# A decoder layer on one core: where the down weights are split into two parts

## The chip, the core and the metric

The kernel runs on one core of a Trainium2 chip. A core has TensorE (matmuls and transposes, into the eight banks of PSUM), VectorE, ScalarE, GpSimd and SyncE, each with its own queue of instructions. Engines wait for one another on semaphores. In the rows they are PE (PEld for its weight loads), DVE, ACT, POOL and SP. The metric is the device time of one execution in microseconds, the median of the runs shown. TensorE's clock has two levels, 1.2 and 2.4 GHz; the profile tells which was granted.

## The reference

One decoder layer on x of 16 batches x 128 tokens x 512 features, all in float32:

```python
x = x + self_attention(layernorm(x))       # 16 heads of 32, rotary, causal
x = x + cross_attention(layernorm(x), ctx) # 32 query heads on 8 key heads of 16
x = x + ffn(layernorm(x))

def ffn(z):                                # weights in 4 bits with scales
    gate_up = einsum('bsh,oh->bso', z, dequant(gate_up_packed, gate_up_scales))
    gate, up = gate_up[..., :1408], gate_up[..., 1408:]
    y = einsum('bsi,hi->bsh', silu(gate) * up, dequant(down_packed, down_scales))
    return y / sqrt(mean(y * y) + 1e-6)
```

## The kernel before

Many products are computed in two parts: a value is rounded to a narrow format (its high part), and the remainder (its low part) is kept beside it. The product then takes three matmuls, high x high, high x low and low x high.

**Turns.** The attention part runs 19 turns. In turn t four blocks are at work: the projections of block t, the self scores and values of block a = t - 1, the cross projections and scores of c = t - 2, the cross values of d = t - 3. Each engine has a function that writes its instructions of one turn in a fixed order: `pe_turn`, `dve_turn`, `act_turn`, `pool_turn`, `sp_turn`. Nothing else sets the order. Turns 0 to 3 and 15 to 18 are written out; turns 4 to 14 are one loop of eleven passes. In turns 0 to 3, 15 and 16 the 4-bit weights are unpacked, and the last piece of w_down is complete in turn 16. Turns 16 to 18 have no new block, and there the first eight blocks of the FFN's normalised input are prepared (`extra_z`, up to three per turn, zs[0] to zs[2]).

The names in the steps below: `project(part, bank, (k,), name)` is a quarter of the q, k or v projection (part 0, 1, 2), three matmuls (L384 to L386). `pe_weights(part)` transposes a third of the raw weights in turn 0 (L355); `act_weights` and `dve_weights` make w_high and w_low of them. `self_scores(j)` is a block of scores whose maximum VectorE takes (L733). q's bias is added by VectorE (L709, qk), the rotation is `cosines` (VectorE) and `sines` (GpSimd, by_sin, L989). `low_part("q")` on GpSimd makes q's low part (L985), `x_all += att2` adds the cross attention of block d to x (L1021). VectorE's z is the normalised input of the next block (L663) or of the cross block c (L777); its rstd comes from GpSimd (L695). `cross_max` (L741) is the maximum of the cross scores.

**FFN.** Four groups of four blocks (512 tokens) follow, behind a point where all engines meet. A group runs over eleven tiles of 128 hidden units. TensorE makes eight units a tile (g0, u0, ... g3, u3, two matmuls each), ScalarE takes g0, u0 and u3 with their scales (L1330), VectorE adds the other five (L1290). Then GpSimd adds up_last to up (L1410), ScalarE takes Silu (L1335), GpSimd multiplies both to h (L1393), ScalarE copies h to h_high (L1325), GpSimd subtracts to h_low (L1398). In GpSimd's queue tile n holds h_low of tile n - 2, h of tile n - 1 and up of tile n. ScalarE's first copy of tile n waits for h of tile n - 2:

```python
act.wait_ge(*h_pool.after(at - 2, "h"))   # act_turn_ffn, tile()
scaled(n, it, "g0", gate[:, slot, :])
scaled(n, it, "u0", up[:, slot, :])
...
hidden_high(*before(n, it, 2), slot)      # waits for the same h, writes h_high
silu(*before(n, it, 1), 1 - slot)
```

The down product of a group runs in TensorE's queue of the next group (`pe_down`), and needs w_down in two parts, wd_high and wd_low. Both are made in group 0, one tile of each per tile of the group: ScalarE's copy (L1349) and GpSimd's subtraction (L1415).

## Time and profile before

| | |
|---|---|
| median of 3 runs | 794.63 us (794.54 to 794.95) |
| profiled execution | 796.07 us, of which 793.9 are its span |
| granted TensorE clock, mean | 0.972 of full |
| PE busy | 715.5 us, 90% |
| DVE, ACT, POOL busy | 560.6, 456.9, 373.6 us |
| attention turns 0 to 15, 16 to 18 | to 414.6 us, to 488.2 us |
| FFN group 0, groups 1 to 3 and the end | to 539.4 us, to 793.9 us |

Starts in the rows are microseconds from the first instruction. The length of a TensorE row includes the depth of the array, so rows overlap; the distance from start to start is what a matmul costs in a sequence. In square brackets stands how long the engine sat idle before the row, and what ended it.

### The profile page before, as it was taken

The page shows a single profiled execution, that of the slowest core. Times are in us where ns is not written, and L with a number is a line of the kernel's source. Part 1 is how long each engine was busy: PE and PEld are TensorE (multiplying, and loading weights), DVE is VectorE, ACT ScalarE, POOL GpSimd, SP SyncE. Part 2 cuts the span into 40 slices and gives each one's busy share as a digit, 9 for nine tenths or more (in the row PEclk, how much of TensorE's full clock was granted, in tenths as well). Part 3 has the DMA queues.
Part 4 walks back from the last instruction along what each step waited for, and adds up shares of the span by engine and source line. Part 5 has one row for each costly group of instructions (what it writes and reads, how often), then busy time and mean ns, then how long its engine had stood idle before and what let it go on. Part 6 is the DMA issues. An engine that isn't in the chain of part 4 may idle for free. (4 is left out here: it accounts for less than half of the span.)

```text
span 793.9 us, 16421 instructions
## 1 busy us (share of the span) xinstructions
PE 715.5 (90%) x5774; PEld 412.0 (52%) x5774; DVE 560.6 (71%) x932; ACT 456.9 (58%) x740; POOL 373.6 (47%) x389
## 2 busy tenths in 40 slices
PE   5788999999999999999997646998999989999997
PEld 4454565555555555555564322224555545555575
DVE  4878988888888888888888555765765666655631
ACT  5555775666656666566677425765445554555540
POOL 0333354434444344443442312997655665656641
PEclk9998999999999999999999768999999999999999
DMA  9600000000000000000000000000000000000111
GB/s 295 215 12 11 2 8 1 1 1 0 1 0 1 1 0 1 0 1 1 1 2 2 2 0 1 1 1 1 1 0 1 1 0 28 27 0 1 47 73 41
DMA packets 17337, 15.54 MB, mean 20 GB/s; under 512 B 10751, under 2 KB 11018, under 8 KB 17294
## 3 DMA queue, kind: packets, MB, share of 16 engines
q1 hardware_dynamic: 15710, 11.84, 4.8%
q10 hardware_dynamic: 1584, 3.15, 1.1%
q8 instruction: 25, 0.41, 0.2%
q14 instruction: 18, 0.15, 0.1%
HBM read 10.59 MB, written 4.19 MB: 19 GB/s over the span
## 5 line engine op out<-in xcount | busy, mean ns | idle before, releaser
L1290 DVE SCALAR_TENSOR_TENSOR gate<-bank,s_gu,gate 128x512 f32<-128x512 f32 x132 | 98.9, 749 | 88.4 <-PE bank L1252 76.6
L1251 PE MATMUL bank<-w_high,v_gu 128*128 128x512 f16 x352 | 136.0, 386 | 10.8 <-DVE w_low L690 4.4
L1252 PE MATMUL bank<-w_low,v_gu 128*128 128x512 f16 x352 | 134.1, 381 | 0.0
L741 DVE TENSOR_REDUCE xneg_max<-bank 128x8 f32<-128x1024 f32 x64 | 77.9, 1218 | 20.4 <-PE bank L429 20.2
L876 ACT ACTIVATE xprob<-bank 128x1024 f32<-128x1024 f32 x64 | 65.6, 1025 | 31.7 <-PE bank L436 31.5
L1330 ACT ACTIVATE up_last<-bank,s_gu 128x512 f32<-128x512 f32 x44 | 30.3, 689 | 91.7 <-PE bank L1252 91.7
L1410 POOL TENSOR_TENSOR up_last<-up,up_last 128x512 f32<-128x512 f32 x44 | 56.9, 1294 | 54.4 <-ACT up_last L1330 54.4
L1251 PEld LDWEIGHTS bank<-w_high,v_gu 128*128 128x128 f16 x352 | 34.1, 97 | 92.5 <-DVE gate L1290 25.3
L1216 PE MATMUL bank<-wd_high,h_high 128*128 128x512 f32 x132 | 75.9, 575 | 2.6 <-DVE gate L1290 2.6
L989 POOL TENSOR_TENSOR by_sin<-qk,cst 128x256 f32<-128x256 f32 x64 | 51.7, 828 | 55.2 <-DVE qk L709 55.2
L384 PE MATMUL bank<-w_high,z_high 128*128 128x512 f16 x192 | 74.2, 387 | 3.3 <-DVE w_low L371 2.4
L386 PE MATMUL bank<-w_high,z_low 128*128 128x512 f16 x192 | 73.7, 384 | 0.0
L385 PE MATMUL bank<-w_low,z_high 128*128 128x512 f16 x192 | 73.6, 384 | 0.0
L1398 POOL TENSOR_TENSOR h_low<-h,h_high 128x512 fp32r<-128x512 f32 x44 | 56.7, 1288 | 29.1 <-ACT h_high L1325 29.0
L695 POOL TENSOR_TENSOR rstd<-var,neg_half 128x1 f32<-128x1 f32 x40 | 23.3, 583 | 97.6 <-DVE var L647 57.9
L1290 DVE SCALAR_TENSOR_TENSOR up<-bank,s_gu,up 128x512 f32<-128x512 f32 x88 | 65.3, 742 | 0.0
L733 DVE TENSOR_REDUCE neg_max<-bank 128x4 f32<-128x512 f32 x64 | 43.5, 688 | 21.3 <-PE bank L400 20.4
L1393 POOL TENSOR_TENSOR h<-gate,up_last 128x512 f32<-128x512 f32 x44 | 56.6, 1287 | 0.6 <-ACT gate L1335 0.6
L1218 PE MATMUL bank<-wd_high,h_low 128*128 128x512 f32 x132 | 52.7, 399 | 0.0
L1217 PE MATMUL bank<-wd_low,h_high 128*128 128x512 f32 x132 | 52.2, 395 | 0.0
L871 ACT ACTIVATE prob<-bank 128x512 f32<-128x512 f32 x64 | 37.9, 598 | 17.1 <-PE bank L408 17.1
L1330 ACT ACTIVATE gate<-bank,s_gu 128x512 f32<-128x512 f32 x44 | 30.3, 688 | 28.0 <-PE bank L1252 14.0
(152 smaller groups left out, 1608.2 us busy)
## 6 DMA issues: line engine op xcount, KB each, us to landing
out<-ctx_all SPq DMA_DIRECT2D x16, 256.0 KB, 2.0
x_all<-in_x SPq DMA_DIRECT2D x1, 3584.0 KB, 14.2
raw_w<-in_L_attn_Wqkv_w ACTq DMA_DIRECT2D x3, 1024.0 KB, 10.2
bias<-in_L_attn_Wqkv_b SPq DMA_DIRECT2D x1, 768.0 KB, 10.0
words<-in_L_ffn_gate_up_packed SPq DMA_DIRECT2D x11, 64.0 KB, 3.0
x_all<-in_x SPq DMA_DIRECT2D x1, 512.0 KB, 9.0
xq_stack<-xmax_rows SPq DMA_DIRECT2D x32, 4.0 KB, 1.7
words<-in_L_ffn_down_packed SPq DMA_DIRECT2D x11, 32.0 KB, 3.4
```

The lines of the kernel that those rows point to most:

```text
L384: nc.tensor.matmul(bank[:], z1_high[:, k, :], w_high[:, k, cols], start=(k == 0), stop=False)
L385: nc.tensor.matmul(bank[:], z1_high[:, k, :], w_low[:, k, cols], start=False, stop=False)
L386: last = nc.tensor.matmul(bank[:], z1_low[:, k, :], w_high[:, k, cols], start=False, stop=(k == KD - 1))
L741: nc.vector.tensor_reduce(xneg_max[:].rearrange("p (u h) -> p u h", u=2)[:, :, XG * j:XG * (j + 1)], x01[:].rearrange("p (u g k) -> p u g ...
L876: nc.scalar.activation(xprob[:, j::4].rearrange("p u g q -> p u (g q)"), x01[:].rearrange("p (u n) -> p u n", u=2), ACT.Exp).then_inc(a4_a ...
L1216: nc.tensor.matmul(banks[b_y + c][:], h_high[:, i, tokens], wd_high[:, i, :], start=(i == 0), stop=False)
L1251: nc.tensor.matmul(unit_bank(n, m)[:], values, z_high[:, n % 2, g, :], start=True, stop=False)
L1252: nc.tensor.matmul(unit_bank(n, m)[:], values, z_low[:, n % 2, g, :], start=False, stop=True).then_inc(t_pe.sem, 1)
L1290: nc.vector.scalar_tensor_tensor(acc[:, slot, :], unit_bank(n, m)[:], s_gu[:, w * IT:(w + 1) * IT, :][:, it, g:g + 1], acc[:, slot, :], AL ...
L1330: nc.scalar.activation(acc, unit_bank(n, m)[:], ACT.Copy, scale=s_gu[:, (m % 2) * IT:(m % 2 + 1) * IT, :][:, it, m // 2:m // 2 + 1]).then_ ...
L1398: nc.gpsimd.tensor_tensor(h_low[:, it, :], h[:, slot, :], h_high[:, it, :], ALU.subtract).then_inc(l_pool.sem, 1)
L1410: nc.gpsimd.tensor_tensor(up_last[:, slot, :], up[:, slot, :], up_last[:, slot, :], ALU.add).then_inc(t_pool.sem, 1)
```

## The change

The split of the down weights leaves group 0. Its eleven copies and eleven subtractions now stand in turns 17 (tiles 0 to 5) and 18 (tiles 6 to 10), at six places of `act_turn` and six of `pool_turn`. `wd_high` lies in the memory of self-attention buffers (z1_high to k_stack) that have their last use in turn 16; for this they are allocated first. `wd_low` lies where w_down does, as before. In `act_turn` four waits in turn 17 guard the reuse.

Besides this the order inside the turns changes at several places, on TensorE, VectorE, ScalarE and GpSimd. All turns with a block t, a or d are touched, not only the last two:

```diff
+        z1_high = sb("z1_high", [P, KD, P], F16, tmp)
+        z1_low = sb("z1_low", [P, KD, P], F16, tmp)
+        qk = sb("qk", [P, NH, 2, HALF], F32, tmp)
+        by_sin = sb("by_sin", [P, NH, 2, HALF], F32, tmp)
+        rot = sb("rot", [P, NH, HD], F32, tmp)
+        q16 = sb("q16", [P, NH, 3, HD], F16, tmp)
+        k16 = sb("k16", [P, NH, 3, HD], F16, tmp)
+        q_stack = sb("q_stack", [3 * HD + 1, NH, P], F16, tmp)
+        k_stack = sb("k_stack", [3 * HD + 1, NH, P], F16, tmp)
         raw_w = instead("raw_w", [P, 12, D], F32)
         xprob = sb("xprob", [P, XKV, XG, P], F32, tmp)
         prob = sb("prob", [P, 4, 4, P], F32, tmp)
...
         z1 = sb("z1", [P, D], F32, tmp)
-        z1_high = sb("z1_high", [P, KD, P], F16, tmp)
...
-        k_stack = sb("k_stack", [3 * HD + 1, NH, P], F16, tmp)
...
         tmp.close()
         down.close()
+        parts = ExitStack()
+        wd_low = sb("wd_low", [P, IT, D], F32R, parts)
+        wd_high = sb("wd_high", [P, IT, D], F32R, parts)
 
...
+        p_act = Steps(sem("down_parts_act"), "high", ahead=0)
+        p_pool = Steps(sem("down_parts_pool"), "low", ahead=0)
         shift_row = Steps(sem("shift_row"), "self", unit=16)
...
+
+        def part_tile(t, i):
+
+            it = (t - NB - 1) * 6 + i if isinstance(t, int) and t > NB else IT
+            return it if it < IT else None
 
         def exists(b):
             return not isinstance(b, int) or 0 <= b < NB
...
             if first(t):
                 pe_weights(pe, 0)
-                pe_weights(pe, 1)
             if exists(d):
                 pe.wait_ge(*a3_dve.after(d, "m3"))
                 pe.wait_ge(*(unpacked(t - 1, "gu") if batch(t - 1) is not None else a3_act.after(d, "ks")))
                 nc.tensor.transpose(t1[0:2 * NH, 0:P], xneg_max[:], ident).then_inc(a4_pe.sem, 1)
+            if first(t):
+                pe_weights(pe, 1)
             if exists(t):
                 pe.wait_ge(*ln_dve.after(t, "z"))
                 if first(t):
...
                 stacks(k16, 0, s1_16)
-            if first(t):
-                pe_weights(pe, 2)
             if exists(t):
...
                 cross_scores_t(2)
-            project(0, q0, (3,), "q")
-            if exists(a):
-                pe.wait_ge(*a2_dve.after(a, "m1"))
-                self_scores(3)
             if exists(t):
                 pe.wait_ge(*a1_dve.after(t, "low"))
                 pe.wait_ge(*(w_dve.after(0, "w7") if first(t) else last_user((a2_dve, t - 2, "att"), (a1_dve, t - 1, "bk"))))
             project(1, q1, (0,))
+            if first(t):
+                pe_weights(pe, 2)
+            if exists(a):
+                pe.wait_ge(*a2_dve.after(a, "m1"))
+                self_scores(3)
+            project(0, q0, (3,), "q")
             if exists(d):
...
-            if exists(c):
-                pe.wait_ge(*a3_dve.after(c, "m2"))
-                cross_scores(3)
             if zs[2] is not None:
                 pe.wait_ge(*l_dve.after(zs[2] - 1, "low"))
                 pe_transposed(pe, zs[2], z1, q0)
+            if exists(c):
+                pe.wait_ge(*a3_dve.after(c, "m2"))
+                cross_scores(3)
+            project(2, q0, (3,), "v")
+            if exists(a):
+                pe.wait_ge(*a2_act.after(a, "den"))
+                nc.tensor.transpose(t0[:, 0:P], den_t[:], ident).then_inc(a2_pe.sem, 1)
+            if isinstance(t, int) and t == FIRST - 1 and batch(t) is not None:
+                pe.wait_ge(*unpacked(t, "gu"))
             if exists(a):
                 pe.wait_ge(*a2_act.after(a, "o"))
                 for j in range(4):
                     last = nc.tensor.transpose(q1[:, j * P:(j + 1) * P], o_t[:, j, :], ident)
                 last.then_inc(a2_pe.sem, 1)
-                pe.wait_ge(*a2_act.after(a, "den"))
-                nc.tensor.transpose(t0[:, 0:P], den_t[:], ident).then_inc(a2_pe.sem, 1)
-            project(2, q0, (3,), "v")
-            if isinstance(t, int) and t == FIRST - 1 and batch(t) is not None:
-                pe.wait_ge(*unpacked(t, "gu"))
 
         def dve_stats(dve, b, steps, st, mv, var, times=1.0):
 
...
                 cosines(0, "q")
+            if zs[0] is not None:
+                dve_low(dve, zs[0], q0)
             if exists(t + 1):
                 if isinstance(t, int) and t + 1 == X_FIRST:
                     dve.wait_ge(loaded["x"], 16)
                 dve_stats(dve, t + 1, ln_dve, st1, mv1, var1)
-            if zs[0] is not None:
-                dve_low(dve, zs[0], q0)
+            if zs[1] is not None:
+                next_z1(zs[1])
             if exists(t - 4):
                 dve.wait_ge(*a4_pool.after(t - 4, "x"))
                 nc.vector.bn_stats(stf[:, t - 4, :], x_all[:, t - 4, :]).then_inc(f_dve.sem, 1)
-            if zs[1] is not None:
-                next_z1(zs[1])
...
+            if part_tile(t, 0) is not None:
+                if t == NB + 1:
+                    act.wait_ge(*a1_pe.after(NB - 1, "v"))
+                    act.wait_ge(*a1_pool.after(NB - 1, "lk"))
+                    act.wait_ge(*a2_pe.after(NB - 1, "ks1"))
+                    act.wait_ge(*a2_pe.after(NB - 1, "st3"))
+                nc.scalar.copy(wd_high[:, part_tile(t, 0), :], w_down[:, part_tile(t, 0), :]).then_inc(p_act.sem, 1)
             if first(t):
                 act_weights(act, 0)
+                act_weights(act, 1)
+            if part_tile(t, 1) is not None:
+                nc.scalar.copy(wd_high[:, part_tile(t, 1), :], w_down[:, part_tile(t, 1), :]).then_inc(p_act.sem, 1)
             if exists(d):
                 act.wait_ge(*shift_rows.after(d - 1, "cross1"))
                 act.wait_ge(*a4_pe.after(d, "max"))
                 nc.scalar.copy(xmax_rows[:], t1[0:2 * NH, 0:P]).then_inc(a4_act.sem, 1)
-            if first(t):
-                act_weights(act, 1)
             if exists(t):
                 act.wait_ge(*a1_pe.after(t - 1, "v"))
                 act.wait_ge(*a1_pe.after(t, "zt"))
                 nc.scalar.copy(z1_high[:].rearrange("p k q -> p (k q)"), t0[:]).then_inc(a1_act.sem, 1)
+            if part_tile(t, 2) is not None:
+                nc.scalar.copy(wd_high[:, part_tile(t, 2), :], w_down[:, part_tile(t, 2), :]).then_inc(p_act.sem, 1)
+            if first(t):
+                act_weights(act, 2)
...
                 nc.scalar.copy(max_rows[:], t0[0:NH, 0:P]).then_inc(a2_act.sem, 1)
+            if part_tile(t, 4) is not None:
+                nc.scalar.copy(wd_high[:, part_tile(t, 4), :], w_down[:, part_tile(t, 4), :]).then_inc(p_act.sem, 1)
             if has_tile(t, 1):
...
+            if part_tile(t, 0) is not None:
+                pool.wait_ge(*p_act.after(part_tile(t, 0), "high"))
+                nc.gpsimd.tensor_tensor(wd_low[:, part_tile(t, 0), :], w_down[:, part_tile(t, 0), :], wd_high[:, part_tile(t, 0), :],
+                                        ALU.subtract).then_inc(p_pool.sem, 1)
+            if exists(c):
+                pool_rstd(pool, c, a3_dve, a3_pool, rstd2, var2)
+            if part_tile(t, 1) is not None:
+                pool.wait_ge(*p_act.after(part_tile(t, 1), "high"))
+                nc.gpsimd.tensor_tensor(wd_low[:, part_tile(t, 1), :], w_down[:, part_tile(t, 1), :], wd_high[:, part_tile(t, 1), :],
+                                        ALU.subtract).then_inc(p_pool.sem, 1)
             if exists(d):
                 pool.wait_ge(*a4_pe.after(d - 1, "pv"))
                 nc.gpsimd.tensor_copy(xv[:, :, 0, :], ctx_all[:, d, :].rearrange("p (j d) -> p j d", j=XKV)).then_inc(a4_pool.sem, 1)
             if exists(c):
-                pool_rstd(pool, c, a3_dve, a3_pool, rstd2, var2)
                 pool.wait_ge(*a3_act.after(c, "hq"))
                 nc.gpsimd.tensor_tensor(xq16[:, :, 1, :], z2[:], xq16[:, :, 0, :], ALU.subtract).then_inc(a3_pool.sem, 1)
...
             if exists(t):
                 pool.wait_ge(*a1_dve.after(t, "bq"))
                 sines(0)
             if zs[1] is not None:
                 pool_rstd(pool, zs[1], n_dve, n_pool, rstd1, var1)
+            if exists(t + 1):
+                pool_rstd(pool, t + 1, ln_dve, ln_pool, rstd1, var1)
             if zs[2] is not None:
                 pool_rstd(pool, zs[2], n_dve, n_pool, rstd1, var1)
-            if exists(t + 1):
-                pool_rstd(pool, t + 1, ln_dve, ln_pool, rstd1, var1)
-            if exists(t):
-                low_part("q", q16, 1)
...
             if exists(d):
                 pool.wait_ge(*a4_dve.after(d, "att"))
                 nc.gpsimd.tensor_tensor(x_all[:, d, :], x_all[:, d, :], att2[:].rearrange("p u j g d -> p (u j g d)"), ALU.add).then_inc(a4_pool.sem, 1)
-            if exists(t):
+            if part_tile(t, 5) is not None:
+                pool.wait_ge(*p_act.after(part_tile(t, 5), "high"))
+                nc.gpsimd.tensor_tensor(wd_low[:, part_tile(t, 5), :], w_down[:, part_tile(t, 5), :], wd_high[:, part_tile(t, 5), :],
+                                        ALU.subtract).then_inc(p_pool.sem, 1)
+            if exists(t):
+                low_part("q", q16, 1)
                 pool.wait_ge(*a1_dve.after(t, "rq"))
                 pool.wait_ge(*a1_dve.after(t, "bk"))
                 sines(1)
...
                 pe.wait_ge(*l_pool.after(n * IT + i, "low"))
-                pe.wait_ge(*s_pool.after(i, "low"))
             if i == 0:
...
                     silu(*before(n, it, 1), 1 - slot)
-                if n == 0:
-                    nc.scalar.copy(wd_high[:, it, :], w_down[:, it, :]).then_inc(s_act.sem, 1)
                 if n and it == IT - 1:
...
                     pool_inverse(pool, n - 2)
-                if n == 0:
-                    pool.wait_ge(*s_act.after(it, "high"))
-                    nc.gpsimd.tensor_tensor(wd_low[:, it, :], w_down[:, it, :], wd_high[:, it, :], ALU.subtract).then_inc(s_pool.sem, 1)
```

Left out are the same move for tiles 2 to 5 of a turn on GpSimd and tiles 3 and 5 on ScalarE, and the places where only the order of the three FFN inputs (zs) moves.

The order of the instructions shows three places. GpSimd in FFN group 0, the rows of one tile in the middle of the group, before:

```order
L1398 TENSOR_TENSOR h_low<-h,h_high 128x512
L1393 TENSOR_TENSOR h<-gate,up_last 128x512
L1410 TENSOR_TENSOR up_last<-up,up_last 128x512
L1415 TENSOR_TENSOR wd_low<-w_down,wd_high 128x512
L1398 TENSOR_TENSOR h_low<-h,h_high 128x512
```

and in the changed kernel:

```order
L1444 TENSOR_TENSOR h_low<-h,h_high 128x512
L1439 TENSOR_TENSOR h<-gate,up_last 128x512
L1456 TENSOR_TENSOR up_last<-up,up_last 128x512
L1444 TENSOR_TENSOR h_low<-h,h_high 128x512
L1439 TENSOR_TENSOR h<-gate,up_last 128x512
```

One of four operations of a tile is gone. GpSimd in turn 3, in the order that the looping turns have too (xq is the cross query's low part, q and k are the low parts of the self query and key), before:

```order
L1007 TENSOR_TENSOR xq<-z,xq 128x32x16
L989 TENSOR_TENSOR by_sin<-qk,cst 128x16x16 x2
L695 TENSOR_TENSOR rstd<-var,neg_half 128x1
L985 TENSOR_TENSOR q<-rot,q 128x16x32
L1021 TENSOR_TENSOR x_all<-x_all,att 128x512
L989 TENSOR_TENSOR by_sin<-qk,cst 128x16x16 x2
L985 TENSOR_TENSOR k<-rot,k 128x16x32
```

and in the changed kernel:

```order
L1044 TENSOR_TENSOR xq<-z,xq 128x32x16
L1017 TENSOR_TENSOR by_sin<-qk,cst 128x16x16 x2
L707 TENSOR_TENSOR rstd<-var,neg_half 128x1
L1068 TENSOR_TENSOR x_all<-x_all,att 128x512
L1013 TENSOR_TENSOR q<-rot,q 128x16x32
L1017 TENSOR_TENSOR by_sin<-qk,cst 128x16x16 x2
L1013 TENSOR_TENSOR k<-rot,k 128x16x32
```

The addition of block d and q's low part have changed places. TensorE in turn 0 (raw_w: transposes of the third third of the weights; bank2 gathers q, bank3 k), before:

```order
L477 MATMUL bank0<-cst,z1 128x128 x4
L355 MATMUL bank4<-cst,raw_w 128x128 x4
L355 MATMUL bank5<-cst,raw_w 128x128 x4
L355 MATMUL bank67<-cst,raw_w 128x128 x8
L384 MATMUL bank2<-w_high,z1_high 128x512
L385 MATMUL bank2<-w_low,z1_high 128x512
L386 MATMUL bank2<-w_high,z1_low 128x512
```

and in the changed kernel, where three quarters of q (bank2) follow z1 directly:

```order
L394 MATMUL bank3<-w_high,z1_high 128x512
L395 MATMUL bank3<-w_low,z1_high 128x512
L396 MATMUL bank3<-w_high,z1_low 128x512
L365 MATMUL bank4<-cst,raw_w 128x128 x4
L365 MATMUL bank5<-cst,raw_w 128x128 x4
L365 MATMUL bank67<-cst,raw_w 128x128 x8
L394 MATMUL bank2<-w_high,z1_high 128x512
L395 MATMUL bank2<-w_low,z1_high 128x512
L396 MATMUL bank2<-w_high,z1_low 128x512
```

The transposes stand between three quarters of q and its last quarter.

## Rows read from the trace of the kernel before

**Rows 1.** Busy time of each engine by stretch (stretch, length; busy and count; clock, DMA).
```profile
414.60:488.20 73.60, 41.98 (x390) 23.04 (x389) 43.38 (x89) 33.66 (x51) 17.32 (x23) 0.79 0.01 1
488.20:539.40 51.20, 44.91 (x176) 13.52 (x177) 36.63 (x55) 36.77 (x64) 46.12 (x38) 1.00 0.00 1
```

**Rows 2.** Timeline, GpSimd in group 0: start, length, engine, line, operation, [idle before <-releaser].
```profile
495.78 1.27 POOL L1393 TENSOR_TENSOR h<-gate,up_last 128x512 f32<-128x512 f32 x1 [0.60 <-ACT gate L1335]
...
505.63 1.28 POOL L1393 TENSOR_TENSOR h<-gate,up_last 128x512 f32<-128x512 f32 x1
...
508.08 1.29 POOL L1415 TENSOR_TENSOR wd_low<-w_down,wd_high 128x512 fp32r<-128x512 f32 x1
509.32 1.28 POOL L1398 TENSOR_TENSOR h_low<-h,h_high 128x512 fp32r<-128x512 f32 x1
510.55 1.27 POOL L1393 TENSOR_TENSOR h<-gate,up_last 128x512 f32<-128x512 f32 x1
```

**Rows 3.** Timeline, ScalarE in the same tile of group 0.
```profile
506.94 0.69 ACT L1330 ACTIVATE gate<-bank,s_gu 128x512 f32<-128x512 f32 x1 [1.52 <-POOL h L1393]
507.53 0.68 ACT L1330 ACTIVATE up<-bank,s_gu 128x512 f32<-128x512 f32 x1
508.10 0.62 ACT L1325 CAST h_high<-h 128x512 fp32r<-128x512 f32 x1
```

**Rows 4.** Timeline, VectorE and ScalarE in turn 17.
```profile
447.16 0.55 DVE L777 TENSOR_SCALAR z<-x_all,mv,rstd 128x512 f32<-128x512 f32 x1 [0.77 <-POOL rstd L695]
...
448.27 1.04 ACT L913 CAST xq<-z 128x1024 f16<-128x1024 f32 x1
```

**Rows 5.** Timeline, TensorE and VectorE in turn 0.
```profile
16.39 2.36 PE L355 MATMUL bank<-cst,raw_w 128*128 128x128 f32 x16
18.70 0.39 PE L384 MATMUL bank<-w_high,z_high 128*128 128x512 f16 x1
...
21.08 0.38 PE L386 MATMUL bank<-w_high,z_low 128*128 128x512 f16 x1
...
23.45 0.68 DVE L709 SCALAR_TENSOR_TENSOR qk<-bank,bias 128x512 f32<-128x512 f32 x1
```

**Rows 6.** Timeline, one looping turn: VectorE, GpSimd, TensorE.
```profile
203.28 0.76 DVE L819 TENSOR_TENSOR att<-bank,inv 128x256 f32<-128x256 f32 x2
...
206.40 0.96 DVE L663 TENSOR_SCALAR z<-x_all,mv,rstd 128x512 f32 x1
...
221.28 0.69 DVE L733 TENSOR_REDUCE neg_max<-bank 128x4 f32<-128x512 f32 x1 [0.82 <-PE bank L400]
...
204.71 1.16 POOL L985 TENSOR_TENSOR q<-rot,q 128x512 f16<-128x512 f32 x1 [3.20 <-ACT q L954]
205.82 1.26 POOL L1021 TENSOR_TENSOR x_all<-x_all,att 128x512 f32 x1
...
208.64 0.40 PE L429 MATMUL bank<-xk_stack,xq_stack 64*128 64x128 f16 x8 [0.35 <-DVE xneg_max L741]
```

**Rows 7.** Part 5 of the page, by_sin on GpSimd (busy, mean ns | idle before).
```profile
L989 POOL TENSOR_TENSOR by_sin<-qk,cst 128x256 f32<-128x256 f32 x64 | 51.7, 828 | 55.2 <-DVE qk L709 55.2
```

**Rows 8.** Line L663, VectorE's z: ns min/median/max, first and last start.
```profile
L663 DVE TENSOR_SCALAR z<-x_all,mv,rstd x24: 534/965/1652, 15.1 to 481.8; 128x512 f32<-128x512 f32 x13, 128x512 f32 x11
```

**Rows 9.** Timeline, turn 3: VectorE and GpSimd.
```profile
106.50 1.65 DVE L663 TENSOR_SCALAR z<-x_all,mv,rstd 128x512 f32<-128x512 f32 x1
...
106.60 1.28 POOL L1021 TENSOR_TENSOR x_all<-x_all,att 128x512 f32<-128x512 f32 x1
```

**Rows 10.** Timeline, TensorE at the start of groups 0 and 1.
```profile
488.27 0.38 PE L1251 MATMUL bank<-w_high,v_gu 128*128 128x512 f16 x1 [2.82 <-ACTq L108]
...
539.43 0.47 PE L1216 MATMUL bank<-wd_high,h_high 128*128 128x512 f32 x1 [2.65 <-DVE gate L1290]
```

**Rows 11.** Busy time and granted clock (PEclk) after these two waits.
```profile
488.27:492.00 3.73, 3.73 (x18) 1.72 (x19) 2.23 (x4) 1.85 (x4) 0.00 (x0) 1.00 0.00 0
540.80:544.40 3.60, 3.60 (x11) 1.93 (x9) 0.70 (x1) 2.30 (x4) 3.60 (x4) 0.53 0.01 2
```

More of the change, by code:

```diff
@@ L513, in pe_turn @@
             project(0, q0, (1,))
+            project(0, q0, (2,))
             if zs[0] is not None:
@@ L622, in pe_turn @@
                 last.then_inc(a2_pe.sem, 1)
+            if zs[2] is not None:
+                pe.wait_ge(*l_dve.after(zs[2] - 1, "low"))
+                pe_transposed(pe, zs[2], z1, q0)
             if exists(c):
@@ L901, in act_turn @@
                 k_copy(0, s1_16)
-            if first(t):
-                act_weights(act, 2)
+            if part_tile(t, 3) is not None:
+                nc.scalar.copy(wd_high[:, part_tile(t, 3), :], w_down[:, part_tile(t, 3), :]).then_inc(p_act.sem, 1)
             if exists(d):
@@ L954, in act_turn @@
                 nc.scalar.copy(q16[:, :, 0::2, :], bc(rot[:], 2, 2)).then_inc(a1_act.sem, 1)
+            if part_tile(t, 5) is not None:
+                nc.scalar.copy(wd_high[:, part_tile(t, 5), :], w_down[:, part_tile(t, 5), :]).then_inc(p_act.sem, 1)
             if exists(a):
@@ L1162, in decoder_layer @@
         l_pool = Steps(sem("hidden_low"), "low")
-        s_act = Steps(sem("down_parts_act"), "high", ahead=0)
-        s_pool = Steps(sem("down_parts_pool"), "low", ahead=0)
         d_pe = Steps(sem("down_pe"), "y0 y1 y2 y3", ahead=IT)
```

45 lines of the change are left out of this document (23 added, 22 removed).

## The prediction

> **What bounds the kernel now.** I read the page's slices first, then busy time by stretch, then the rows of each engine where the program changes stage. Three stages matter. In the attention turns (46 to 414.6 us) TensorE is the limit, with a few short gaps. In the last three turns (414.6 to 488.2) no engine is: TensorE is busy 42 of 73.6 us, ScalarE 33.7, GpSimd 17.3, and the time is a chain that hops between engines [rows 1]. In FFN group 0 (488.2 to 539.4) GpSimd is busy 46.1 of 51.2 us, VectorE and ScalarE under 37 [rows 1]. There the rows of GpSimd show four operations of a tile back to back (h, up_last, wd_low, h_low) and the next h 4.92 us after the last one (505.63 to 510.55) [rows 2]. After group 0 TensorE is the limit again.
>
> **Group 0.** The change takes out wd_high (ScalarE) and wd_low (GpSimd) of eleven tiles. It would be wrong to subtract wd_low's 1.29 us from each tile: another loop stands right behind. ScalarE's gate copy of tile n+2 waits for h of tile n (505.63 to 506.94, 1.31 us); up follows 0.59 later, the copy h_high 0.57 after that and lasts 0.62 [rows 2, 3]. GpSimd's h_low waits for that copy (0.03 to 0.1 us to be seen, I take 0.07), and the next h stands 1.23 behind h_low (509.32 to 510.55) [rows 2]. So 1.31 + 0.59 + 0.57 + 0.69 + 1.23 = 4.39 us per tile instead of 4.92. Without wd_low GpSimd would sit idle for some 0.7 us in front of each h_low. up_last fits between h and h_low. VectorE needs 36.6/11 = 3.3 us a tile, ScalarE 3.3 before its copy goes [rows 1], so neither is next. The first h (495.78) stands behind the first Silu, whose chain holds no split that anything waits for [rows 2], so it stays. The gate of the last tile (10) waits for h of tile 8: eight periods, 8 x 0.53 = **-4.2 us**. Bounds: -0 (something I don't see holds the tile at 4.92) and 11 x 1.23 = -13.5.
>
> **The split in turns 17 and 18.** Added: six copies of about 0.6 us (as h_high [rows 3]) and six subtractions of 1.29 [rows 2] in turn 17, five of each in turn 18; 6.7 us for ScalarE and 14.2 for GpSimd, which are idle 40 and 56 us of the last three turns [rows 1]. They stand in the queues at places where the engine waits for others, so I cost them at nothing but for one: z of the last cross block (VectorE, 447.16, 0.55 us) follows a GpSimd rstd, and now a wd_low starts right behind that rstd. VectorE's z waits while GpSimd runs such an operation (see below), so it would end near 447.1 + 1.27 + 0.28 = 448.6 instead of 447.71; the ScalarE cast that reads it starts at 448.27 [rows 4]. **+0.3**, bounds 0 and +2 (a second and third stall of that kind).
>
> **Turn 0.** TensorE's 16 transposes of the v weights (16.39 to 18.70, 2.31 us) stood ahead of the projections, while z_low was awaited. Now they stand behind three quarters of q and the first quarter of k. q's last matmul ended at 21.08 + 0.38 = 21.46; it is pushed back by three matmuls (0.65; eleven steps take 2.38 from 18.70 to 21.08, so 0.22 each) and the transposes, to 24.42. VectorE took q at 23.45, so some 0.97 us is uncovered [rows 5]. That row has no idle time ahead of it, VectorE came straight from other work, so what it loses there I count as lost. The transposes were themselves held up before, so 0.6 is the other end; I take **+0.8**.
>
> **The looping turns.** Three moves touch every turn. First, q's last quarter changes places with k's first, with a score block between them. The work is the same. Behind the score block VectorE's fourth max takes 0.69 us (221.28) [rows 6]; q's last quarter now ends 0.65 us after that block, so q is there when VectorE is: nothing. Were that cover gone, a turn would lose up to 0.65. Second, v's last quarter goes ahead of the two transposes of the attention output; TensorE has the same work and VectorE takes v last anyway: nothing.
>
> Third, on GpSimd x_all += att2 goes ahead of q's low part. Here VectorE's z (206.40) lies in the way. It lasts 0.96 us where its shortest case is 0.53 [rows 8], and ends 0.28 us after x_all's end at 205.82 + 1.26 = 207.08: VectorE waits until GpSimd's operation is over. TensorE then waits 0.35 us for the max behind z (208.64) [rows 6]. After the change x_all can start when att2 is there, at 203.28 + 0.76 + about 0.1 = 204.1 to 204.2; q's low part (1.16) follows, and by_sin starts near 206.5. So z arrives at a seam between two GpSimd operations. In turn 3 it arrived 0.10 us before such a seam (106.50, x_all at 106.60) and had to wait x_all out, 1.65 us [rows 9]. If z gets through, it ends at 206.93 and up to 0.35 us per turn is gained; if by_sin's first half (0.83 [rows 7]) goes first, it ends near 207.6 and a turn loses about 0.25. Eleven passes: -3.9 to +2.7. The rows of before let it fall either way, so I take **0** and keep both ends. The Trainium skill ("SBUF — State Buffer", Who interferes with whom) says that whichever of VectorE and GpSimd starts first keeps the shared port for its whole instruction. [rows 6, 9] agree with that; by it z waits out q's low part in any case, and the sum stays the same until the seam is decided.
>
> In turn 3 itself x_all (1.28) no longer stands where z waits, by_sin's half (0.83) does: z and the max behind it come 0.45 earlier. Bounds 0 and -0.45; I take **-0.4**.
>
> **TensorE's clock.** Before group 1 TensorE idles 2.65 us (539.43), and from 540.8 to 544.4 the granted clock is 0.53 [rows 10, 11], near the lower level of 1.2 GHz. That costs 3.6 x 0.47 = 1.7 us. After the change the idle shrinks by one period's saving to about 2.1. But 2.82 us of idle ahead of 488.27 was followed by a clock of 1.00 [rows 10, 11], so the two rows disagree on when it falls. Bounds 0 and -1.7; I take half, **-0.8**.
>
> **Sum.** -4.2 + 0.3 + 0.8 + 0 - 0.4 - 0.8 = -4.3 us. The profiled execution took 796.07 us (793.9 of span and 2.2 around it), so 791.8 by itself. It is 1.4 above the median of the runs, 794.63; the same difference on the median gives **790.3 us**.
>
> **Rivals.**
> - The seam is lost in every looping turn. For: turn 3 lost at 0.10 us. Against: in the old looping turn z did get in between two GpSimd operations (x_all and by_sin) once it had waited. 790.3 + 2.7 = 793.0.
> - Slower: z waits for both halves of by_sin. It then ends near 206.5 + 1.66 + 0.28 = 208.4 instead of 207.36, and TensorE waits 1.05 us more in each of eleven passes, 11.6 us: 801.9. It decides from 0.4 us per pass on (4.3/11). For: z waited out a whole 1.28 us operation in turn 3. Against: it has never waited past a second one; the old z got in right behind x_all.
> - Group 0 doesn't speed up: a tile stays at 4.92 because ScalarE or TensorE's banks pace it. Against: nothing on TensorE or VectorE ends within 1 us of h. Then 0.3 + 0.8 - 0.4 = +0.7 and no clock gain: 795.3.
> - GpSimd alone paces group 0 with three operations, 3.69 us a tile, because h_high is ready earlier than I think. 8 x 1.23 = -9.8 instead of -4.2: 784.7. Against: the order of ScalarE's queue (gate, up, h_high) behind the wait for h is fixed.
>
> **Chances.** Forecast 0.65, seam lost 0.18, slower rival 0.06, group 0 unchanged 0.05, GpSimd alone 0.06. A measurement of this kernel tells 0.2% (1.6 us) from no change, so faster means under 793.0. The forecast's own range, 786.8 to 793.2, comes from the seam (-3.9, here cut to -2.7) and the clock (-0.8) below, and from the seam (+2.0) and the clock (+0.8) above; that lets out the last three cases and a sliver of the second. Faster: nearly all of the forecast, half of the seam's case, all of the last: 0.62 + 0.12 + 0.06 = 0.80. Within: 0.03 + 0.06 + 0.03 = 0.12. Slower: 0.08.
>
> **What would show it.** In group 0: h to h near 4.4 us with GpSimd idle ahead of h_low, released by h_high; 3.7 or 4.9 would refute that step. At the start of group 1: TensorE's idle near 2.1 us. In turn 0: q taken by VectorE near 24.3. In the loop: a period of 24.8 us less 0.35 to plus 0.25; z's length tells who won the seam. In turns 17 and 18: wd_low under waits, z near 447 stretched to about 1.4 us, and the end of the last turn at most 2 us later than the end of the one before it has moved. The prediction is wrong if the looping period moves by over 0.4 us, or if a wd_low or wd_high stands in the chain of waits in the last turns.

## The result and the profile after

The changed kernel takes 791.74 us (median of 17 runs, 786.41 to 793.47), the kernel before 794.79 us beside it (17 runs, 791.55 to 797.63): the medians lie 3.05 us apart. Taken over all runs (means 790.9 and 795.1) the ratio is 0.9947 with an interval of 0.9931 to 0.9964, some 4.2 us. A second set gave 791.50 us and 0.9951 (0.9936 to 0.9966). The forecast was 790.3 us, 4.3 us less. The sum came out; several of its terms did not, and they made up for each other.

The profiled execution took 790.93 us, a span of 788.8 against 793.9. Where its 5.1 us came from, by rows at which both kernels can be compared (us):

| from – to | before | after | difference | forecast |
|---|---|---|---|---|
| start – cross block's z of turn 2 | 62.56 | 62.96 | +0.40 | +0.8 |
| – the same z of turn 4 (turns 2, 3) | 56.08 | 55.49 | -0.59 | -0.4 |
| – turn 14 (ten looping passes) | 248.01 | 246.66 | -1.35 | 0 |
| – turn 15 | 26.03 | 24.71 | -1.32 | 0 |
| – first FFN product (turns 15 to 18) | 95.59 | 95.61 | +0.02 | +0.3 |
| – first h (the opening of group 0) | 7.51 | 9.19 | +1.68 | 0 |
| – first product of group 1 | 43.65 | 39.43 | -4.22 | -4.2 |
| – end | 254.47 | 254.75 | +0.28 | -0.8 |

**Group 0.** Timeline of GpSimd in group 0 (start, length, engine, line, operation, [idle before <-releaser]):

```profile
502.18 1.27 POOL L1444 TENSOR_TENSOR h_low<-h,h_high 128x512 fp32r<-128x512 f32 x1 [0.65 <-ACT h_high L1373]
503.41 1.27 POOL L1439 TENSOR_TENSOR h<-gate,up_last 128x512 f32<-128x512 f32 x1
504.64 1.27 POOL L1456 TENSOR_TENSOR up_last<-up,up_last 128x512 f32<-128x512 f32 x1
506.56 1.28 POOL L1444 TENSOR_TENSOR h_low<-h,h_high 128x512 fp32r<-128x512 f32 x1 [0.66 <-ACT h_high L1373]
507.80 1.27 POOL L1439 TENSOR_TENSOR h<-gate,up_last 128x512 f32<-128x512 f32 x1
```

and of ScalarE beside it:

```profile
504.71 0.69 ACT L1378 ACTIVATE gate<-bank,s_gu 128x512 f32<-128x512 f32 x1 [1.50 <-POOL h L1439]
505.30 0.68 ACT L1378 ACTIVATE up<-bank,s_gu 128x512 f32<-128x512 f32 x1
505.87 0.62 ACT L1373 CAST h_high<-h 128x512 fp32r<-128x512 f32 x1
```

h stands 4.39 us behind h (503.41 to 507.80), where it was 4.92 [rows 2]. wd_low's place is now idle time of 0.65 us, and what ends it is ScalarE's h_high, the third in its queue behind the wait for h: the loop that the forecast summed. The stretches, against [rows 1] (stretch, length, busy time of PE, PEld, DVE, ACT, POOL with counts, granted clock, DMA):

```profile
411.66:485.43 73.77, 42.02 (x390) 23.01 (x391) 44.96 (x88) 39.39 (x62) 31.36 (x34) 0.79 0.01 1
485.43:534.05 48.62, 45.33 (x176) 14.19 (x177) 36.94 (x55) 31.53 (x53) 34.78 (x28) 0.96 0.00 1
486.00:490.00 4.00, 4.00 (x13) 1.49 (x11) 2.56 (x4) 1.27 (x2) 0.00 (x0) 0.57 0.00 0
534.00:538.00 4.00, 3.95 (x10) 2.11 (x10) 1.22 (x2) 1.49 (x3) 2.62 (x3) 0.57 0.00 0
```

GpSimd's eleven subtractions moved from the second stretch (46.1 to 34.8 us busy) into the first (17.3 to 31.4), which grew by no more than 0.2 us. But both group starts are now at a clock near the lower level (0.57); before, that of group 0 was at 1.00 [rows 11].

**The opening of group 0.** Timeline, TensorE and GpSimd:

```profile
485.43 0.38 PE L1299 MATMUL bank<-w_high,v_gu 128*128 128x512 f16 x1 [2.92 <-ACTq L108]
494.62 1.28 POOL L1439 TENSOR_TENSOR h<-gate,up_last 128x512 f32<-128x512 f32 x1 [1.82 <-ACT gate L1383]
534.05 0.53 PE L1264 MATMUL bank<-wd_high,h_high 128*128 128x512 f32 x1 [2.12 <-DVE gate L1338]
```

The first h comes 9.19 us after the first product, not 7.51 [rows 2, 10]. The idle time ahead of group 1 shrank as forecast (2.65 to 2.12 us), and the clock fell all the same. Its length does not decide that: see e13.

**The looping turn**, against [rows 6]: GpSimd, VectorE and TensorE.

```profile
203.63 1.27 POOL L1068 TENSOR_TENSOR x_all<-x_all,att 128x512 f32 x1 [3.24 <-DVE att L833]
204.86 1.15 POOL L1013 TENSOR_TENSOR q<-rot,q 128x512 f16<-128x512 f32 x1
205.80 0.54 DVE L675 TENSOR_SCALAR z<-x_all,mv,rstd 128x512 f32 x1
205.97 1.64 POOL L1017 TENSOR_TENSOR by_sin<-qk,cst 128x256 f32<-128x256 f32 x2
207.91 0.40 PE L439 MATMUL bank<-xk_stack,xq_stack 64*128 64x128 f16 x8 [0.22 <-DVE xneg_max L753]
```

z won the seam: it starts 0.17 us ahead of by_sin and takes 0.54 us instead of 0.96. TensorE's wait fell from 0.35 to 0.22, and a pass takes 24.67 us instead of 24.80.

**Turn 0**, against [rows 5] (two lines of TensorE, one of VectorE):

```profile
18.11 0.39 PE L394 MATMUL bank<-w_high,z_high 128*128 128x512 f16 x1 [2.33 <-DVE z_low L770]
22.39 1.80 PE L365 MATMUL bank<-cst,raw_w 128*128 128x128 f32 x15
...
24.99 0.69 DVE L721 SCALAR_TENSOR_TENSOR qk<-bank,bias 128x512 f32<-128x512 f32 x1 [2.04 <-PE bank L396]
```

The transposes that used to fill the wait for z_low are gone from there, TensorE idles 2.33 us, and q is taken 7.62 us after z_low (17.37) instead of 5.49 (17.96 to 23.45).

**Turn 17**, against [rows 4]:

```profile
443.89 1.27 POOL L1037 TENSOR_TENSOR wd_low<-w_down,wd_high 128x512 fp32r<-128x512 f32 x1
444.06 1.38 DVE L789 TENSOR_SCALAR z<-x_all,mv,rstd 128x512 f32<-128x512 f32 x1 [0.77 <-POOL rstd L707]
...
445.47 1.04 ACT L937 CAST xq<-z 128x1024 f16<-128x1024 f32 x1 [0.56 <-DVE z L789]
```

z waits out wd_low and ends 0.28 us behind it, as forecast.

### The profile page after: what moved, and what is told of

Read it like the earlier page. It is cut to its first block and busy times, and to the rows that moved or that the text cites. A ratio compares the mean times of both kernels' runs of the same rounds, so it can differ in the third digit from the quotient of the medians.

```text
span 788.8 us, 16394 instructions
## 1 busy us (share of the span) xinstructions
PE 716.8 (91%) x5774; PEld 413.6 (52%) x5774; DVE 553.6 (70%) x932; ACT 457.2 (58%) x740; POOL 380.3 (48%) x389
## 5 line engine op out<-in xcount | busy, mean ns | idle before, releaser
L1017 POOL TENSOR_TENSOR by_sin<-qk,cst 128x256 f32<-128x256 f32 x64 | 56.8, 908 | 59.1 <-DVE qk L721 59.1
L1013 POOL TENSOR_TENSOR k<-rot,k 128x512 f16<-128x512 f32 x16 | 18.6, 1161 | 61.8 <-ACT k L1004 61.8
## 6 DMA issues: line engine op xcount, KB each, us to landing
raw_w<-in_L_attn_Wqkv_w ACTq DMA_DIRECT2D x3, 1024.0 KB, 10.5
bias<-in_L_attn_Wqkv_b SPq DMA_DIRECT2D x1, 768.0 KB, 10.5
```

## The experiments

Theory: the terms add up, and each belongs to its own edit. The rivals: the split needs the new order; the order is neutral; the clock takes back what an edit wins.

### e1_split_only: the split without the new order

```diff
 (the kernel before)
+ wd_high / wd_low pieces in turns 17 and 18, memory of dead buffers
- wd_high / wd_low in FFN group 0
```

> The kernel before with the split alone moved into turns 17 and 18 (and the memory that this needs); every other order is that of before. Theory A, the parts of the change add up: group 0 has a product h every 4.39 us instead of 4.92, so 8 x 0.53 = 4.2 us go, the looping turns stay at 24.80 us each, and turns 17 and 18 pay 0.2 to 1.0 us for five GpSimd operations of 1.23 us each; the total is 3.2 to 4.0 us under before, or 1.5 to 2.3 us under it if group 0 opens at the lower clock as it did in the changed kernel. Rival B, the split pays only with the new order: without it the subtractions hold up z of the last turns or x_all, turns 17 and 18 grow by 2.5 us or more, and the total is within 1.5 us of before.

794.14 us, 0.9988 (0.9975 to 1.0001). Group 0 has its 4.39 us, the loop its 24.82, but from turn 17's z to the first FFN product it takes 42.71 us instead of 41.11. ScalarE in turn 18:

```profile
469.11 0.62 ACT L896 CAST wd_high<-w_down 128x512 fp32r<-128x512 f32 x1
469.63 0.62 ACT L900 CAST wd_high<-w_down 128x512 fp32r<-128x512 f32 x1
470.15 0.25 ACT L904 CAST xmax_rows<-bank 32x128 f16<-32x128 f32 x1
...
472.74 0.60 PE L446 MATMUL bank<-xq_stack,xk_stack 64*128 64x512 f16 x2 [3.47 <-DMA xq_stack<-xmax_rows]
```

Two pieces of the split stand ahead of the small copy that feeds a row transfer, and it starts 0.71 us later than before (469.44); TensorE waits 3.47 us for the transfer instead of 2.69. In the changed kernel the transposes of the FFN's z come earlier (464.15 on ScalarE), the two pieces fall into idle time, and that wait is 2.69 again. The other 0.9 us is turn 18's last transposes, at half rate here (1.97 us against 1.09). The opening took 8.86 us. So theory A has the right gain and too small a cost; B has the place. That the order of the transposes alone mends it was read from the rows, not tried.

### e2_order_only: the new order without the split

```diff
 (the changed kernel)
- wd_high / wd_low pieces in turns 17 and 18
+ wd_high / wd_low in FFN group 0, as before
```

> The changed kernel with the split back in FFN group 0; the new order of the turns alone is left. Theory A: the looping turns take 24.67 us (eleven passes give 1.5 us), group 0 has 4.92 us between products, turn 0 hands q over 1 to 2 us late and turns 1 to 3 give most of that back; the total is 0.5 to 1.5 us under before. Rival B, the order is neutral and only makes room for the split: looping turns of 24.67 us but a total within 0.5 us of before, since turn 0 takes what they give.

794.75 us, 0.9990 (0.9975 to 1.0005). Looping turns of 24.67 us; the first FFN product at 485.80, 2.5 us sooner than before; group 0 back at 4.92. But the opening takes 10.42 us. The order wins 2.5 us up to the FFN and the opening gives 2.9 back in this trace: between A and B. From turn 17's z to the first FFN product it is 41.38 us, and 41.37 with the split: in the new order no cost of the split shows in these turns. The same stretch takes 40.37 to 41.48 us in the other traces that have the split in this order and no filler, so a cost of some tenths could hide there.

### e3_turn0_old: turn 0's weights where they were

```diff
 (the changed kernel, PE; the ScalarE and VectorE parts likewise)
+    pe_weights(pe, 1)          ahead of the transposes of turn 0
+    pe_weights(pe, 2)          ahead of q's projection
-    pe_weights(pe, 1), pe_weights(pe, 2) in their new places
```

> The changed kernel with the weight work of turn 0 (transposes, ScalarE and VectorE parts) where the kernel before had it. Theory A, the lateness of turn 0 is a price of the order: q of turn 0 is ready 0.8 to 2.1 us sooner and the total falls by as much, to 789.6 to 791.0 us where the changed kernel has 791.7. Rival B, a stretch at the lower clock falls somewhere in turns 0 and 1 in either order: turn 0 is sooner, turn 1 is later by the same 1.3 to 2 us, and the total is within 0.5 us of the changed kernel.

789.31 us, 0.9925 (0.9900 to 0.9951). The total points to A, but its interval overlaps that of the changed kernel; the rows decide. The edit takes back a VectorE step too, `dve_weights(2)`, which the change had put ahead of the division of the cross attention. z_low and q on VectorE in this kernel, then in e6 below, the changed kernel again:

```profile
18.63 0.69 DVE L769 TENSOR_TENSOR z_low<-bank,z_high 128x512 f16<-128x512 f32 x1
24.13 0.68 DVE L720 SCALAR_TENSOR_TENSOR qk<-bank,bias 128x512 f32<-128x512 f32 x1
```

```profile
18.23 0.69 DVE L770 TENSOR_TENSOR z_low<-bank,z_high 128x512 f16<-128x512 f32 x1
24.18 0.69 DVE L721 SCALAR_TENSOR_TENSOR qk<-bank,bias 128x512 f32<-128x512 f32 x1 [0.36 <-PE bank L396]
```

5.50 us against 5.95. In all seven traces with the old order of turn 0 (before, e1, e3, e10 to e13) it is 5.49 or 5.50; with the new one 5.93 to 5.95 in four and 7.62 in three, those three at half rate. From z_low to the z of turn 2 the old order takes 43.9 to 45.2 us and the new one 45.6 to 47.3, 1.3 us more in the mean. Part of this is the clock: of the traces in which it falls twice on that way, the three with the old order take 45.2 us and the six with the new one 45.6 to 46.1, 0.6 us more.

### e5_h_high_first: h rounded first in group 0

```diff
                 act.wait_ge(*h_pool.after(at - 2, "h"))
+                if not n and before(n, it, 2)[0] >= 0:
+                    hidden_high(*before(n, it, 2), slot)
                 scaled(n, it, "g0", gate[:, slot, :])
                 scaled(n, it, "u0", up[:, slot, :])
```

> The changed kernel with one move: in FFN group 0 ScalarE rounds h (0.6 us) before it scales the two first products of the tile (0.6 us each), not behind them. Theory A, group 0 is paced by the loop product h, gate, up, rounded h, h_low, product h (4.39 us): taking gate and up out of it leaves GpSimd's own 3.7 us or the path through silu of 3.8 to 3.9 us, so a product comes every 3.7 to 3.9 us and 8 x 0.5 to 0.7 = 4 to 5.5 us go: 786.2 to 787.7 us. Rival B, something else sets the 4.39 us (VectorE's sums or TensorE's products, that also wait for gate): the period stays within 0.1 us of 4.39 and the total within 0.8 us of the changed kernel.

787.54 us, 0.9905 (0.9882 to 0.9928). Nine periods take 36.25 us, 4.03 each (3.73 to 4.27), not 4.39. ScalarE, then GpSimd:

```profile
510.23 0.62 ACT L1373 CAST h_high<-h 128x512 fp32r<-128x512 f32 x1 [1.23 <-POOL h L1441]
510.75 0.68 ACT L1378 ACTIVATE gate<-bank,s_gu 128x512 f32<-128x512 f32 x1
...
511.53 1.27 POOL L1446 TENSOR_TENSOR h_low<-h,h_high 128x512 fp32r<-128x512 f32 x1
512.76 1.27 POOL L1441 TENSOR_TENSOR h<-gate,up_last 128x512 f32<-128x512 f32 x1
514.41 1.27 POOL L1458 TENSOR_TENSOR up_last<-up,up_last 128x512 f32<-128x512 f32 x1 [0.38 <-DVE up L1338]
```

The loop through ScalarE did set the 4.39. Without it h_low no longer waits; GpSimd is busy 33.6 of 36.25 us and now waits now and then for VectorE's last sum, so the mean period stays above GpSimd's own 3.7 and a little above A's 3.9. The nine periods give 3.3 us; at the first product of group 1 2.3 of them are left (37.14 us from the first h, where the changed kernel takes 39.43).

### e12_before_h_first: the same move in the kernel before

```diff
 (the kernel before, the same two places in act_turn_ffn)
```

> The kernel before, where group 0 still splits the down weights, with h rounded ahead of gate and up in group 0. Theory A, there GpSimd's own four operations (4 x 1.23 us = 4.92 us a tile) set the period, not the loop through ScalarE: the period stays at 4.9 us and the total within 0.8 us of before. Rival B, the loop through ScalarE sets it there too (by the sum of the loop 0.57 us less a tile): a period of 4.4 us and 4 us less.

795.43 us, 1.0005 (0.9991 to 1.0019): A. ScalarE, then GpSimd:

```profile
507.02 0.62 ACT L1325 CAST h_high<-h 128x512 fp32r<-128x512 f32 x1 [1.53 <-POOL h L1395]
...
508.11 1.29 POOL L1417 TENSOR_TENSOR wd_low<-w_down,wd_high 128x512 fp32r<-128x512 f32 x1
509.34 1.29 POOL L1400 TENSOR_TENSOR h_low<-h,h_high 128x512 fp32r<-128x512 f32 x1
510.57 1.29 POOL L1395 TENSOR_TENSOR h<-gate,up_last 128x512 f32<-128x512 f32 x1
```

h_high ends 1.1 us sooner than before (507.64, 508.72 by [rows 3]) and nothing moves: four GpSimd operations back to back, 4.91 us. So the same edit is worth nothing while GpSimd is full, and 3.3 us over nine periods after the split has left.

### e9_pool_old: GpSimd's old order in the turns

```diff
+            if exists(t):
+                low_part("q", q16, 1)
             if exists(d):
                 ... x_all += att2
             if exists(t):
-                low_part("q", q16, 1)
```

> The changed kernel with GpSimd's old order in the turns: the low part of q ahead of the sum into x_all. Theory A, the seam of the looping turn is decided by which of the two stands first: the next z meets by_sin again, takes 0.96 us instead of 0.54, and a pass takes 24.80 us instead of 24.67, 1.5 us more over eleven passes. Rival B, the 0.13 us a pass come of the new order of TensorE and VectorE: the pass stays at 24.67 us and the total within 0.4 us of the changed kernel.

793.00 us, 0.9974 (0.9948 to 0.9999); a pass takes 24.82 us: A. GpSimd and VectorE at the seam:

```profile
207.66 1.27 POOL L1070 TENSOR_TENSOR x_all<-x_all,att 128x512 f32 x1
208.24 0.98 DVE L675 TENSOR_SCALAR z<-x_all,mv,rstd 128x512 f32 x1
208.90 1.59 POOL L1017 TENSOR_TENSOR by_sin<-qk,cst 128x256 f32<-128x256 f32 x2
```

z waits out x_all again (207.66 + 1.27 = 208.93, z ends 0.29 later). The moved x_all alone makes the 0.15 us of a pass. Turn 3 shows it too: from the z of turn 3 to that of turn 4, 27.66 us here and 27.67 before, 27.12 with the new order.

### e6_after_again: the changed kernel once more

```diff
 (no edit)
```

> The changed kernel once more, as the measure for the others of this set and for a second trace of it. Theory A, what the traces showed of the order is fixed by the program: looping turns of 24.67 us, no wait for the row transfer in turn 15, group 0 with 4.39 us between products, and an opening of group 0 of 8.8 to 10.4 us from its first product on TensorE to the first h, at the lower clock; only turns 0 to 3 move by up to 1.7 us with the clock. Rival B, the opening too is a matter of the run: 7.5 us at full clock this time, and the total 1.5 us or more under 791.7.

791.50 us; loop 24.67, turn 15 24.71, group 0 4.37 to 4.39, the opening 10.45 us at half rate: A.

### e13_before_again: the kernel before once more

```diff
 (no edit)
```

> The kernel before once more, for a second trace of it: which of the differences between the two first traces belong to the change. Theory A, two of them belong to the execution that was traced: the 7.5 us opening of group 0 at full clock and the 1.3 us wait for the row transfer in turn 15, since two kernels with the order of before or nearly so opened in 8.9 and 9.2 us and one of them had no such wait; then this trace opens in 8.8 to 10.5 us and turn 15 takes 24.85 us between its z and the one ahead, not 26.03. Rival B, they belong to the kernel: 7.5 us and 26.0 us again, and the change really lost 1.7 us at the opening and really won 1.2 us in turn 15. The time is within 0.2% of before in either case.

794.24 us, 0.9995 (0.9966 to 1.0024). First FFN product and first h:

```profile
487.19 0.38 PE L1251 MATMUL bank<-w_high,v_gu 128*128 128x512 f16 x1 [2.83 <-ACTq L108]
...
494.71 1.28 POOL L1393 TENSOR_TENSOR h<-gate,up_last 128x512 f32<-128x512 f32 x1 [0.59 <-ACT gate L1335]
```

7.52 us, so B for these two traces: the kernel before opens group 0 at full clock in both, the other eight kernels without fillers take 8.8 to 10.5 us (nine traces). Yet e12, which differs from before only behind this point, opened in 9.20. That the loss of 1.7 to 2.9 us comes with the changed kernel is therefore likely (all eight traces with a part of the change, one of three without), but not shown, nor what brings it. It comes in two ways: in five of the nine traces (the changed kernel's first, e3, e9, e10, e12) the clock falls 0.6 to 1.3 us behind the first product, in four (e1, e2, e5, e6) it had been at the lower level since the last turns.

At group 1 this trace differs from the first one of the same program (TensorE, then the stretch behind):

```profile
538.39 0.47 PE L1216 MATMUL bank<-wd_high,h_high 128*128 128x512 f32 x1 [2.66 <-DVE gate L1290]
539.76:543.36 3.60, 3.60 (x18) 2.12 (x16) 1.82 (x3) 2.31 (x4) 3.60 (x4) 1.00 0.01 2
```

As long an idle time, 2.66 us, and a clock of 1.00 behind it, where [rows 10, 11] have 0.53. Over all traces but e11's, which fills the place, an idle time of 2.66, 2.65, 2.13, 1.75 or 1.73 us there (e13, e12, e1, e5, e10) was followed by the full clock, one of 2.65, 2.67, 2.11 to 2.13 or 1.76 (before; e2; the changed kernel twice, e3, e7 and e9; e8) by the lower one. The lower one costs 1.6 us: from here to the end it takes 252.9 us, and 254.5 in the first trace. Turn 15 took 25.49 us, between the two: see below.

### e7_fill and e8_h_first_fill: TensorE kept at work ahead of group 0

```diff
+            if isinstance(t, int) and t == NB + 2:
+                for _ in range(12):
+                    nc.tensor.matmul(s0[:], ident16, w_high[:, KD - 1, 0:D], start=True, stop=True)
```

> The changed kernel with twelve products of 128x512 whose result nobody reads, 2.6 us of TensorE at full clock, behind its last transposes of the attention turns; TensorE sat idle 2.92 us there. Theory A, the half-rate stretch at the opening of group 0 comes of that idle time: with TensorE at work until the FFN the clock stays at 1.00, the opening takes 7.5 us instead of 9.2 and the total falls by 1.3 to 1.9 us against the changed kernel of the same set. Rival B, the stretch has another cause and the filler only moves it or adds to it: the opening keeps 8.8 us or more and the total is within 0.6 us, or above by up to 0.5 us where the filler delays the first product.

> The changed kernel with both: h rounded first in group 0 and the twelve filling products. Theory A, the two gains add up, about 3.3 us of group 0 (a product every 4.03 us instead of 4.39, nine periods) and 1.3 to 1.9 us of its opening: 785.5 to 787.2 us if the changed kernel has 791.7 in this set. Rival B, the opening's gain is not there: 788.0 to 788.8 us.

e7: 788.96 us, 0.9918 (0.9891 to 0.9945); e8: 788.32 us, 0.9909 (0.9883 to 0.9934). Both open at full clock, 7.51 and 7.52 us: with TensorE at work in that stretch the clock did not fall behind it. That the idle time alone brings the half rate is not shown, as both traces of before idle as long (2.82 and 2.83 us) and open at full clock. e7 is 2.5 us under e6, with intervals that just overlap; in its trace the opening gains 2.9 us and the way from turn 17's z to the FFN grows by 2.2. But e8 is not quicker than e5 without the filler (0.9905), so the two gains don't add up: e8's trace has the lower clock at the start of group 1, behind 1.76 us of idle time, e5's the full one behind 1.75, and from there to the end they take 254.8 and 253.1 us.

### e10_turn0_h and e11_turn0_h_fills: the versions put together

```diff
 e10: e3's places in turn 0 and e5's move in group 0
 e11: e10, e7's filler, and ahead of group 1:
+            if n == 1:
+                pe.wait_ge(*unit_done(IT - 1, "g0"))
+                for _ in range(8):
+                    nc.tensor.matmul(banks[0][:], ident16, ..., start=True, stop=True)
```

> The changed kernel with the weight work of turn 0 in its old place and, in group 0, h rounded first. Theory A, the two are independent: the second z of turn 2 stands at 62.5 us instead of about 64.0, which lasts to the end (1.5 us), and group 0 gives 3.3 us; ratio to before 0.9947 - 0.0019 - 0.0042 = 0.989 or less, 785.0 to 786.8 us. Rival B, the start of turn 0 is taken back by the clock in turns 1 to 3: 787.3 us or more, as with h alone.

> The same with two fillers on TensorE whose results nobody reads: twelve products (2.6 us) behind the attention turns and eight (1.7 us) ahead of group 1, in the idle time of both places. Theory A, the lower clock at the openings of groups 0 and 1 comes of these idle stretches, so both open at full clock: 1.3 to 1.7 us at the first and 1.0 to 1.6 us at the second are gained, 2.3 to 3.3 us under the kernel without fillers. Rival B, a lower clock that is kept off in one place comes in another place soon behind it: the openings are quicker but the total is within 1 us of the kernel without fillers.

e10: 785.11 us, 0.9875 (0.9853 to 0.9898): A by the total; it beats both kernels, the changed one by some 6 us. The z of turn 2 stands at 63.03 us, between A's 62.5 and 64.0, and the opening takes 9.20 us. e11: 784.54 us, 0.9871 (0.9847 to 0.9894), within 0.6 us of e10: B. Stretches of e10, then of e11, then e11's fillers on TensorE:

```profile
480.00:483.50 3.50, 0.58 (x7) 0.37 (x5) 1.73 (x5) 0.59 (x1) 2.12 (x2) 1.00 0.00 0
483.50:492.70 9.20, 9.20 (x35) 3.85 (x36) 6.07 (x9) 5.17 (x8) 1.27 (x2) 0.81 0.00 0
529.00:533.00 4.00, 3.17 (x15) 1.84 (x15) 2.17 (x5) 1.87 (x5) 2.50 (x3) 1.00 0.00 0
```

```profile
478.00:482.00 4.00, 3.18 (x14) 2.85 (x15) 1.07 (x4) 1.60 (x3) 1.27 (x1) 0.50 0.00 0
485.75:493.20 7.45, 7.45 (x35) 3.42 (x36) 5.82 (x9) 5.04 (x8) 1.27 (x1) 1.00 0.00 0
```

```profile
481.43 3.71 PE L652 MATMUL bank<-w_high,cst 128*128 128x512 f16 x12
485.75 0.38 PE L1306 MATMUL bank<-w_high,v_gu 128*128 128x512 f16 x1 [0.60 <-ACTq L108]
```

The opening takes 7.51 us instead of 9.20, but the half rate of the last turns lasted on into the fillers, which took 3.71 us instead of 2.6, and the FFN began later. Ahead of group 1 there was nothing to win, as e10 was at 1.00 there already.

## Why the prediction was right in its sum and wrong in steps

- **Group 0: right.** 4.39 us a tile was forecast and measured, -4.22 us against -4.2. That it is the loop through ScalarE was shown by breaking it (e5: 4.03 us) and that GpSimd had paced it before by breaking it there (e12: 4.91).
- **Turns 17 and 18: the number fits, the step is not borne out.** z stretched to 1.38 us as forecast (about 1.4), and ScalarE's cast starts 1.41 us behind its start instead of 1.11. But the +0.26 from turn 17's z to the FFN is there in e2 too, which has no split and a z of 0.55 us, so that it fits the forecast +0.3 is luck. A wd_low thus does stand in a chain of waits in turn 17, one of the signs that the prediction named, but no delay of it shows at the FFN. "I cost them at nothing" held only because the transposes stand earlier, by the rows: e1 pays 0.7 us for two ScalarE pieces ahead of a copy.
- **Turn 0: mis-sized.** +0.8 was forecast. The uncovered part of q's delay is 0.46 us (5.95 against 5.49), under the lower end of 0.6; where the lower clock followed the idle time in front of q it is 2.13. From z_low to the z of turn 2 the order costs 1.3 us in the mean of seven traces each, some 0.6 at an equal number of falls of the clock; e3 takes 2.2 us less than that mean of the new order, e10 0.9. The term had no clock in it.
- **The loop: the step that failed.** I took 0 between -3.9 and +2.7 and it is -0.13 us a pass, -1.5 over eleven (e9 takes it back). z won, with a gain smaller than the 0.35 us of the wait: the wait fell to 0.22 only, since the scores that the next max reads are late then (that max waits 0.20 us for TensorE, and none before). The sentence that z waits out q's low part in any case did not come true either: z kept 0.54 us (see the last section).
- **Turn 3:** -0.4 forecast, -0.55 measured.
- **The clock: wrong in place and sign.** -0.8 was put on the start of group 1, on the ground that a shorter idle time may keep the clock up. The idle time there shrank as forecast, to 2.12 us, and the clock still fell; e13 idles 2.66 us and keeps it. So the length of this wait, on which the term was built, does not tell the clock. The start of group 0, which I took for safe by [rows 11], lost 1.7 to 2.9 us instead. The mean granted clock of the runs is 0.970 before and 0.965 in the second set of the changed kernel, which fits; it doesn't tell where, as e10, with an opening of 9.20 us, has 0.970.
- **Turn 15, which the forecast did not speak of,** gave 1.3 us in the first pair of traces; whether more than 0.14 of it is a gain of the change is open (below).

So -4.2 - 1.5 - 0.55 and turn 15 stand against +1.3 at turn 0, the opening's +1.7 to +2.9 and small change. Group 0 alone gives the -4.2; that all the rest sums to about nothing is luck. (The upper end of the range, 790.3 + 2.0 + 0.8, is 793.1 and not 793.2; nothing hangs on it.) Of the rivals, the lost seam, the slower one and the unchanged group 0 did not come; "GpSimd alone paces group 0" (3.69 us a tile) was refuted by the changed kernel itself, with 4.39 us and 0.65 us of idle time in each tile; even with h_high first (e5) the period is 4.03.

## What to carry to other kernels

Taking work off a full engine is worth only the distance to the next loop behind it: sum that loop from rows first, then look for the operation in it that needs not be there (here one copy moved ahead of two others, worth 3.3 us in nine tiles after the split and nothing before it). Work moved into idle time is free only where no small operation that feeds a transfer or a wait is queued behind it. Behind an idle stretch of TensorE the lower clock may follow or not, with the same length in the same program, so one trace can't price it; taking the idle stretch away helps only if the clock does not fall somewhere else.
